# Table loads ahead of their waits, and convolution weights spread by TensorE

## The chip, the cores and the metric

The program runs on all eight cores of one Trainium2 chip. Each core has five engines that take their instructions in the order in which they are written and wait for each other by semaphores: TensorE (PE, matrix products), VectorE (DVE), ScalarE (ACT, functions from tables), GpSimd (POOL) and SyncE (SP), which here issues every transfer. The time is that of the slowest core in microseconds of the device. The kernel before takes 266.93 us, the median of three runs (266.61 to 266.98).

## The reference

Input are 2048 rows of 128 numbers (x) and a 2048x2048 matrix (adj). All is float32. Two residual blocks follow each other:

```
h  = relu(adj @ layernorm(x) @ gcn_w + gcn_b);  h = layernorm(h) * ln_g + ln_b
xc, z = split(h @ w_in)                              # 256 channels each
u  = silu(sum_k shift(xc, 3-k) * conv_w[:, k] + conv_b)   # 4 taps along the rows
dt, B, C = split(u @ w_xp);  dt = softplus(dt @ w_dt + b_dt)
state = exp(dt * A) * state + dt * B * u             # 16 states a channel, along 2048 rows
y  = (state @ C + u * D_skip) * silu(z)
x  = x + y @ w_out
x  = x + mixture(layernorm(x))                       # 8 experts, hidden 341, the best 2 of each row
```

## The kernel before, in words

The scan runs along the rows, so every core computes it for all 2048 rows, turned such that its own 2 tiles of 128 rows lie at the end of chunks. The rows are cut into five chunks (0 to 4) of 256, 384, 384, 512 and 512 rows; chunks 2 and 4 hold the core's own tile, for which y, the experts and the output are computed.

For a chunk k the work goes: `graph` (adj times x, 16 matmuls that add into a PSUM bank, one for each tile of 128 rows of x; `graph:i@k` is matmul i of chunk k), `g` (times gcn_w, after a bias matmul of one row, L370), `turn` (transposes of the normalized rows `h_nrm`), `x:0` and `x:1` (the two halves of the 256 channels: w_in and the four taps in one, L387, with weights `w_tap`), `xp` (L394, gives `xps` with dt, B and C), `dt:0` and `dt:1` (L399), and then the scan: ScalarE's `decay` (L599, exp, into a ring of 3 banks), GpSimd's `drive` (L851), VectorE's `sum` (L742, L745, L751). The matrix `B` goes to memory (`store_b`) and comes back spread over all partitions (`load_b`, `b_row`). `own.*` are the pieces of the own tiles.

The order of the pieces on each engine is written out by hand in the strings `ORDER`: a token `decay:7-12@0` is six pieces. A piece's own code writes its waits, then its instructions. Pieces of different chunks stand mixed in these strings.

`w_tap` is the product of w_in and the convolution's weights, for four taps (`fold`, L677). Its input `conv_wb` is a part of the buffer `c_row`: the 4x256 weights, spread to all 128 partitions by the transfer (L249, L307). `fold` waits for both weight transfers.

ScalarE holds one set of tables at a time. `table(...)` (L498) issues a load (L501) if none of the sets named is in place. The sets are exp with ln, exp with tanh, and silu. In each piece the call stands behind the waits, so that the load takes the piece's first wait with it. There are 18 loads besides the first one (L496).

Of the kernel before, what the change touches and what calls it, by code (L numbers as in the profile page):

```python
# [8 lines left out]
ALU = mybir.AluOpType  # L9
# [52 lines left out]
for first in (0, 4):  # L62
# [8 lines left out]
        load_x:0@0 load_adj:0@0 load_x:1-2@0 load_adj:1@0 load_x:3@0 load_adj:2-3@0 load_adj:0@1 load_cst:0@0 load_adj:1-3@1  # L71
        load_w:0-1@0 load_adj:4-7@1 load_adj:0-3@2 store_b:0@0 load_adj:4-5@2 load_b:0@0 load_adj:6@2 load_b:1@0
# [6 lines left out]
        graph:0-15@0 graph:0@1 g:0@0 graph:1-5@1 turn:0@0 graph:6-7@1 x:0-1@0 graph:8@1 xp:0@0 graph:9-10@1 dt:0-1@0  # L79
# [27 lines left out]
        nm_x:3@0 prep:0@0 graph_rows:0@0 graph_norm:0@0 fold:0@0 top:0@0 q:0@0 dt:0@0 after:0@0 top:1@0 dtu:0@0 q:1@0 dt:1@0  # L107
# [52 lines left out]
def build_kernel(nc, A, out, b_rows, c_rows):  # L160
    with ExitStack() as ctx:
# [9 lines left out]
        def over(ap, shape):  # L171
            return ap.broadcast_to(shape)
# [35 lines left out]
        conv_wb = c_row[:, 0:TAPS * HALVES].rearrange("p (a h) t -> p a (h t)", a=TAPS)  # L208
# [22 lines left out]
        def out_bank(o, e):  # L231
# [8 lines left out]
            act_fade pool_fade act_decay pool_drive dve_drive dve_sum dve_ring pool_state  # L240
# [8 lines left out]
        w_loads = [(weights[:], A["weights"]), (conv_wb, A["conv_w"].partition_broadcast(P))]  # L249
# [102 lines left out]
        def _(pe):  # L352
            def piece(what, i, k):
                T = WIDTH[k]
                if what == "graph":
# [138 lines left out]
        def _(act):  # L494
# [9 lines left out]
            def piece(what, i, k):  # L504
                T, W, b = WIDTH[k], LEAD[k], k % 2
                if what == "a_exp":
                    act.wait_ge(S["ld_cst"], 16)
                    table(EXP_LN, EXP_TANH)
                    act.activation(a_neg[:], a_log, ACT.Exp).then_inc(S["act_a"], 1)
                elif what == "x_rows":  # L510
                    rows = slice(i * XPIECE, (i + 1) * XPIECE)
                    if i == 0:
                        act.wait_ge(S["pool_set"], SETS)
                    act.wait_ge(S["dve_stat1"], i + 1)
                    table(EXP_LN)
# [15 lines left out]
                elif what == "graph_rows":  # L531
                    act.wait_ge(S["dve_statg"], k + 1)
                    table(EXP_LN)
# [14 lines left out]
                elif what == "x":  # L548
                    act.wait_ge(S["pe_x"], 2 * k + i + 1)
# [4 lines left out]
                    table(SILU)  # L554
                    act.activation(u[:, b, i, 0:T], spare(f"x{i}", k)[:, 0:T], ACT.Silu, bias=conv_b[:, i:i + 1]).then_inc(S["act_u"], 1)
                elif what == "xp":
                    act.wait_ge(S["pe_xp"], k + 1)
# [12 lines left out]
                elif what == "ew":  # L570
                    act.wait_ge(S["act_abs"], 2 * k + i + 1)
                    table(EXP_LN, EXP_TANH)
# [4 lines left out]
                elif what == "ln":  # L577
                    act.wait_ge(S["act_low"], 2 * k + i + 1)
                    act.wait_ge(S["dve_top"], 2 * k + i + 1)
                    table(EXP_LN)  # L580
                    act.activation(spare(f"dt{i}", k)[:, 0:T], low[:, i, 0:T], ACT.Ln).then_inc(S["act_ln"], 1)
                elif what == "fade":
                    act.wait_ge(S["dve_after"], 2 * k + 2)
                    if k > 1:
                        act.wait_ge(S["pool_fade"], k - 1)
                    table(EXP_LN, EXP_TANH)
# [15 lines left out]
            def own_piece(what, i, k):  # L602
                if what == "z":
                    act.wait_ge(S["pe_z"], k + 1)
                    table(SILU)
# [10 lines left out]
                elif what == "top_exp":  # L616
                    act.wait_ge(S["dve_top8"], k + 1)
                    act.activation(low_top[:], top[:, 0:1], ACT.Identity, scale=-1.0).then_inc(S["act_neg"], 1)
                    act.wait_ge(S["act_neg"], k + 1)
                    table(EXP_LN, EXP_TANH)  # L620
# [25 lines left out]
        def _(dve):  # L646
            def piece(what, i, k):
# [288 lines left out]
```

## Time and profile before

| | us |
|---|---|
| median of 3 runs | 266.93 |
| lowest, highest | 266.61, 266.98 |
| the profiled execution | 268.13 |
| its span on the slowest core (core 5) | 266.3 |
| spans of cores 0 to 7 | 261.3, 264.1, 261.5, 263.8, 262.5, 266.3, 265.9, 260.0 |
| busy on core 5: PE, DVE, ACT, POOL | 192.7, 195.2, 172.9, 154.5 |

The busy times are of the whole span; which engine sets the pace differs from stage to stage. A row of a timeline gives the start, the duration (of all its instructions, where it has more than one: x8), the engine, the line, the operation and its tiles, and in brackets for how long the engine had been idle and what ended that. A float32 matmul appears as two records, so "x16" at L387 is eight matmuls.

### The profile page before, as it was taken

To read this page: it belongs to the slowest core of one execution; us is meant where nothing else is said; L and a number is where in the kernel's file an instruction comes from. 1 tells how busy PE (TensorE), PEld (TensorE's weight loads), DVE (VectorE), ACT (ScalarE), POOL (GpSimd) and SP (SyncE) were. 2 spreads that over 40 slices of the span, in tenths; PEclk is the share of its full clock that TensorE was granted. 3 is DMA by queue.
4 is the path that set the end of the run, shared out by engine and by line. 5 is a ranking of instruction groups with operands and counts; after the bars stand their busy time and mean duration, and the time that the engine had idled before them with its cause. 6 is when DMAs were issued, how large, how long until landed. Compare 5 with 4: busy or idle time off the path is not lost.

```text
span 266.3 us, 3157 instructions; the slowest of 8 cores (260.0 to 266.3 us)
## 1 busy us (share of the span) xinstructions
PE 192.7 (72%) x724; PEld 120.2 (45%) x724; DVE 195.2 (73%) x637; ACT 172.9 (65%) x329; POOL 154.5 (58%) x99
## 2 busy tenths in 40 slices
PE   0899799995999949999657977106286334467995
PEld 0575555652454413334344433106385113266995
DVE  2612128635934799696799987999999999998455
ACT  2543366999679998976554499997395654630560
POOL 0000004993197997635895579999479999911000
PEclk9999999998699968999975799555599655559999
DMA  6999959994989963999843222632222420000000
GB/s 159 321 292 254 327 168 262 277 345 177 251 195 212 233 214 101 328 211 280 317 165 123 79 80 85 236 141 95 79 82 80 148 89 0 0 1 2 11 0 12
DMA packets 13005, 42.86 MB, mean 161 GB/s; under 512 B 1525, under 2 KB 2117, under 8 KB 12474
## 3 DMA queue, kind: packets, MB, share of 16 engines
q1 hardware_dynamic: 12986, 42.65, 52.9%
q14 instruction: 13, 0.11, 0.2%
q8 instruction: 6, 0.10, 0.2%
HBM read 42.37 MB, written 0.28 MB: 160 GB/s over the span
## 4 chain that ended last, share of the span: by engine, by line
DVE 29%; PE 25%; DMA 17%; ACT 12%; issue 12%; SPq 5%; POOL 1%; ACTq 0%; DVEq 0%; POOLq 0%
DVE drive L742 8%; DMA b_row<-b_rows 7%; PE SPARE L387 7%; DMA c_row<-in_conv_w 7%; PE GRAPH L363 6%; DVE HS L745 6%; ACT RING L599 5%; DVE drive L751 5%; ACT L501 4%; DMA b_rows<-xps 3%; PE GRAPH L483 2%; PE HS L363 2%; SPq L319 2%; DVE after L718 1%; DVE prod L764 1%
## 5 line engine op out<-in xcount | busy, mean ns | idle before, releaser
L851 POOL TENSOR_TENSOR drive<-dtu,b_row 128x768 f32<-128x768 f32 (+2 forms) x80 | 151.3, 1926 | 77.8 <-DMA b_row<-b_rows 53.8
L599 ACT ACTIVATE RING<-after,a_neg 128x512 f32<-128x512 f32 (+2 forms) x160 | 91.6, 598 | 38.6 <-DVE HS L745 29.7
L363 PE MATMUL GRAPH<-adj_sb,xn 128*128 128x512 f32 (+2 forms) x128 | 56.4, 591 | 11.1 <-DMA adj_sb<-in_adj 7.4
L751 DVE SCALAR_TENSOR_TENSOR drive<-RING,drive 128x256 f32<-128x256 f32 (+2 forms) x96 | 49.8, 552 | 18.2 <-ACT RING L599 14.6
L363 PEld LDWEIGHTS GRAPH<-adj_sb,xn 128*128 128x128 f32 x128 | 27.7, 224 | 33.1 <-issue 14.5
L423 PE MATMUL OWNB<-prod,consts 128*128 128x256 f32 x64 | 23.8, 508 | 21.8 <-DVE prod L764 21.8
L742 DVE CUSTOM_DVE_ANT_0 drive<-RING,drive,faded 128x256 f32<-128x256 f32 (+1 forms) x64 | 34.1, 533 | 6.6 <-POOL drive L851 3.7
L387 PE MATMUL SPARE<-h_t,w_tap 128*128 128x384 f32 (+2 forms) x80 | 32.5, 556 | 4.0 <-DVE w_tap L677 1.9
L745 DVE TENSOR_TENSOR_SCAN HS<-RING,state,drive 128x128 f32<-128x128 f32 x64 | 31.5, 492 | 2.3
L501 ACT ACT_TABLE_LOAD x18 | 23.1, 1283 | 11.2 <-PE SPARE L387 8.3
L423 PEld LDWEIGHTS OWNB<-prod,consts 128*128 128x128 f32 x64 | 14.7, 248 | 31.1 <-DVE prod L764 26.2
L387 PEld LDWEIGHTS SPARE<-h_t,w_tap 128*128 128x128 f32 x80 | 16.0, 206 | 20.1 <-issue 12.0
L454 PE MATMUL SPARE<-x_now,w 128*85 128x128 f32 (+1 forms) x64 | 11.2, 330 | 8.4 <-DVE th L806 7.0
L454 PEld LDWEIGHTS SPARE<-x_now,w 128*85 128x85 f32 (+1 forms) x64 | 9.7, 217 | 9.6 <-issue 9.6
L469 PE MATMUL SPARE<-x_now,w 128*128 128x128 f32 (+1 forms) x72 | 12.0, 321 | 2.8 <-DVE hid L818 2.8
L695 DVE SCALAR_TENSOR_TENSOR top_dt<-SPARE,ew 128x384 f32<-128x384 f32 (+2 forms) x10 | 5.8, 578 | 10.1 <-ACT ew L573 10.1
L469 PEld LDWEIGHTS SPARE<-x_now,w 128*128 128x128 f32 (+1 forms) x72 | 11.1, 221 | 3.5 <-issue 3.5
L363 PE MATMUL HS<-adj_sb,xn 128*128 128x384 f32 x32 | 11.5, 493 | 0.0
L764 DVE TENSOR_TENSOR prod<-HS,c_row 128x512 f32<-128x512 f32 x16 | 11.0, 687 | 0.0
L399 PE MATMUL SPARE<-xps,weights 9*128 9x384 f32 (+2 forms) x20 | 8.4, 530 | 1.9 <-ACT xps L565 1.9
L483 PE MATMUL GRAPH<-w,hid 128*128 128x128 f32 (+1 forms) x72 | 9.4, 276 | 0.4 <-DVE out_sb L825 0.4
L818 DVE TENSOR_TENSOR hid<-th,SPARE 128x512 f32<-128x512 f32 (+1 forms) x9 | 6.1, 681 | 4.6 <-ACT th L637 2.4
(131 smaller groups left out, 239.4 us busy)
## 6 DMA issues: line engine op xcount, KB each, us to landing
adj_sb<-in_adj SPq DMA_DIRECT2D x20, 512.0 KB, 10.1
b_row<-b_rows SPq DMA_DIRECT2D x20, 512.0 KB, 3.8
adj_sb<-in_adj SPq DMA_DIRECT2D x16, 384.0 KB, 11.3
b_row<-b_rows SPq DMA_DIRECT2D x16, 384.0 KB, 8.5
w<-in_w SPq DMA_DIRECT2D x2, 1364.0 KB
c_row<-c_rows SPq DMA_DIRECT2D x2, 1024.0 KB, 7.7
xn<-in_x SPq DMA_DIRECT2D x4, 256.0 KB, 6.9
w<-in_w SPq DMA_DIRECT2D x2, 512.0 KB
```

Source lines behind the costliest of these rows:

```text
L363: pe.matmul(GRAPH_OF[k][:, 0:T], xn[:, i, :], src[:, i % PIECE[k], :], start=(i == 0), stop=(i == JT - 1))\
L387: mm = pe.matmul(spare(f"x{i}", k)[:, 0:T], w_tap[:, tap, i * P:(i + 1) * P], h_t[:, k % 2, tap:tap + T], start=(tap == 0), stop=(tap == T ...
L423: mm = pe.matmul(Y, ident, prod[:, (PAIRS * k + i) % PRODS, s].rearrange("p h t -> p (h t)"), start=False, stop=(i == PAIRS - 1 and s == P ...
L454: mm = pe.matmul(banks[i % len(banks)][0:HT[m], s * P:(s + 1) * P], w1[:, col:col + HT[m]], x_now[:], start=True, stop=True)
L469: mm = pe.matmul(banks[i % len(banks)][0:HT[m], s * P:(s + 1) * P], w3[:, col:col + HT[m]], x_now[:], start=True, stop=True)
L483: mm = pe.matmul(out_bank(k, e), hid[0:HT[m], (k * NG + i) % HIDS, s * P:(s + 1) * P], w2[0:HT[m], m, e, :], start=opens, stop=(m == 1), s ...
L501: act.preload_act_table_set(names[0])
L599: act.activation(RING[at % RINGS][:, 0:T], after[:, b, h, 1:T + 1], ACT.Exp, scale=a_neg[:, h, n:n + 1])\
L742: dve.tensor_tensor_reduce(mine[:, 0:W], ring[:, 0:W], mine[:, 0:W], 1.0, faded[:, h, n:n + 1], ALU.mult, ALU.add, accum_out=state[:, h, n ...
L745: dve.tensor_tensor_scan(hs[:, n % PAIR, h, :], ring[:, W:T], mine[:, W:T], state[:, h, n:n + 1], ALU.mult, ALU.add).then_inc(S["dve_ring" ...
L751: dve.scalar_tensor_tensor(mine[:, 0:W], ring[:, 0:W], 1.0, mine[:, 0:W], ALU.mult, ALU.mult, accum_out=into[:, h, n:n + 1]).then_inc(S["d ...
L851: pool.tensor_tensor(drive[:, at % DRIVES, :, 0:T], dtu[:, k % 2, :, 0:T], over(rows[:, i % B_STATES[k], :].unsqueeze(1), [P, HALVES, T]), ...
```

## The change

It has two parts, one for the convolution's weights, one for table loads; the order strings change in three places.

The weights come as one row of 1024 numbers to one partition. TensorE spreads the row with two matmuls of a column of ones by 512 numbers each (`conv:0-1@0`) into the two banks `SPARE`, and `fold` becomes two products of two taps each, which read these banks. The transfers of consts and weights are issued ahead of the tiles of chunk 1.

The calls of `table` stand ahead of the waits in every piece that has one, and `xp` of chunk 0 gets a call of its own.

```diff
 ORDER "sp":
-        load_x:0@0 load_adj:0@0 load_x:1-2@0 load_adj:1@0 load_x:3@0 load_adj:2-3@0 load_adj:0@1 load_cst:0@0 load_adj:1-3@1
-        load_w:0-1@0 load_adj:4-7@1 ...
+        load_x:0@0 load_adj:0@0 load_x:1-2@0 load_adj:1@0 load_x:3@0 load_adj:2-3@0 load_cst:0@0 load_w:0-1@0 load_adj:0-3@1
+        load_adj:4-7@1 ...
 ORDER "pe":
-        graph:0-15@0 graph:0@1 g:0@0 graph:1-5@1 turn:0@0 ...
+        graph:0-15@0 graph:0@1 g:0@0 conv:0-1@0 graph:1-5@1 turn:0@0 ...
 ORDER "dve":
-        ... graph_norm:0@0 fold:0@0 top:0@0 ...
+        ... graph_norm:0@0 fold:0-1@0 top:0@0 ...
-        conv_wb = c_row[:, 0:TAPS * HALVES].rearrange("p (a h) t -> p a (h t)", a=TAPS)
+        conv_row = c_row[0:1].rearrange("p n t -> p (n t)")[:, 0:TAPS * DI]
-        w_loads = [(weights[:], A["weights"]), (conv_wb, A["conv_w"].partition_broadcast(P))]
+        w_loads = [(weights[:], A["weights"]), (conv_row, A["conv_w"])]
 TensorE:
+                if what == "conv":
+                    if i == 0:
+                        pe.wait_ge(S["pool_set"], SETS)
+                        pe.wait_ge(S["ld_w"], 16 * len(w_loads))
+                    pe.matmul(SPARE[i][:], ones_row[:], conv_row[:, i * 512:(i + 1) * 512], start=True, stop=True).then_inc(S["pe_conv"], 1)
-                        pe.wait_ge(S["dve_fold"], 1)
+                        pe.wait_ge(S["dve_fold"], 2)
 VectorE, fold:
-                    dve.wait_ge(S["ld_w"], 16 * len(w_loads))
-                    dve.tensor_tensor(w_tap[:], conv_wb, over(w_in[:, 0:DI].unsqueeze(1), [P, TAPS, DI]), ALU.mult).then_inc(S["dve_fold"], 1)
+                    dve.wait_ge(S["pe_conv"], i + 1)
+                    taps = slice(i * TAPS // 2, (i + 1) * TAPS // 2)
+                    dve.tensor_tensor(w_tap[:, taps, :], SPARE[i][:].rearrange("p (a c) -> p a c", c=DI),
+                                      over(w_in[:, 0:DI].unsqueeze(1), [P, TAPS // 2, DI]), ALU.mult).then_inc(S["dve_fold"], 1)
 ScalarE, x (the same in a_exp, x_rows, graph_rows, ew, ln, fade, decay, own.z, own.top_exp, own.silu):
                 elif what == "x":
+                    table(SILU)
                     act.wait_ge(S["pe_x"], 2 * k + i + 1)
...
-                    table(SILU)
                     act.activation(u[:, b, i, 0:T], spare(f"x{i}", k)[:, 0:T], ACT.Silu, bias=conv_b[:, i:i + 1]).then_inc(S["act_u"], 1)
                 elif what == "xp":
+                    if k == 0:
+                        table(EXP_LN)
                     act.wait_ge(S["pe_xp"], k + 1)
 host:
-        "conv_w": np.asarray(L0_gnn_conv_w).T,
+        "conv_w": np.asarray(L0_gnn_conv_w).T.reshape(1, TAPS * DI),
```

In the rows of the order below a name after "waits" is a semaphore; `ld_adj4` is set by the tile `load_adj:0@1`, the first of chunk 1. Line numbers are those of each file.

TensorE behind the last graph matmul of chunk 0, before:

```order
L363 MATMUL HS<-adj_sb,xn 128x384 [waits ld_adj4]
L370 MATMUL GRAPH<-consts,ones_row 128x256 [waits act_z,pool_set,ld_cst]
L374 MATMUL GRAPH<-consts,z_sb 128x128 x2
L363 MATMUL HS<-adj_sb,xn 128x384 [waits ld_adj4]
L363 MATMUL HS<-adj_sb,xn 128x384 [waits ld_adj5] x2
L363 MATMUL HS<-adj_sb,xn 128x384 [waits ld_adj6] x2
L379 MATMUL GRAPH<-consts,h_nrm 128x128 [waits dve_hn]
```

And now, at the same place:

```order
L368 MATMUL HS<-adj_sb,xn 128x384 [waits ld_adj4]
L375 MATMUL GRAPH<-consts,ones_row 128x256 [waits act_z,pool_set,ld_cst]
L379 MATMUL GRAPH<-consts,z_sb 128x128 x2
L359 MATMUL SPARE<-c_row,ones_row 128x512 [waits ld_w,pool_set]
L359 MATMUL SPARE<-c_row,ones_row 128x512
L368 MATMUL HS<-adj_sb,xn 128x384 [waits ld_adj4]
L368 MATMUL HS<-adj_sb,xn 128x384 [waits ld_adj5] x2
L368 MATMUL HS<-adj_sb,xn 128x384 [waits ld_adj6] x2
L384 MATMUL GRAPH<-consts,h_nrm 128x128 [waits dve_hn]
```

Two matmuls (L359) have come between `g:0@0` and the second graph matmul of chunk 1. `turn:0@0` (L379 before, L384 now) and the x matmuls stand behind them; otherwise the order is the same.

SyncE's transfers from the start of chunk 0's last tiles, the difference:

```order
 L302 DMA xn<-in_x 128x512
 L319 DMA adj_sb<-in_adj 128x1024 x2
-L319 DMA adj_sb<-in_adj 128x768
 L304 DMA consts<-in_consts 128x446
-L319 DMA adj_sb<-in_adj 128x768 x3
 L307 DMA weights<-in_weights 128x1160
-L307 DMA c_row<-in_conv_w 128x1024
-L319 DMA adj_sb<-in_adj 128x768 x8
+L307 DMA c_row<-in_conv_w 1x1024
+L319 DMA adj_sb<-in_adj 128x768 x12
 L322 DMA b_rows<-xps 16x256
 L319 DMA adj_sb<-in_adj 128x768 x2
```

The first 128x768 tile of chunk 1 has moved behind consts, weights and the row, and so have the next three behind the weights; the row's transfer writes 1x1024 instead of 128x1024.

ScalarE from the first silu of chunk 0, before:

```order
L501 ACT_TABLE_LOAD [waits pe_x]
L555 ACTIVATE u<-SPARE,consts 128x256
L555 ACTIVATE u<-SPARE,consts 128x256 [waits pe_x]
L565 ACTIVATE xps<-SPARE,consts 64x128 [waits pe_xp]
L565 ACTIVATE xps<-SPARE,consts 64x128
L569 ACTIVATE ew<-SPARE 128x256 [waits pe_dt]
L501 ACT_TABLE_LOAD [waits act_abs]
```

And now:

```order
L506 ACT_TABLE_LOAD
L560 ACTIVATE u<-SPARE,consts 128x256 [waits pe_x] x2
L506 ACT_TABLE_LOAD
L572 ACTIVATE xps<-SPARE,consts 64x128 [waits pe_xp]
L572 ACTIVATE xps<-SPARE,consts 64x128
L576 ACTIVATE ew<-SPARE 128x256 [waits pe_dt]
L580 ACTIVATE ew<-ew 128x256 [waits act_abs]
```

The first load has lost its wait, which its operation has now; the second has moved from behind the `abs` (L569) to the place ahead of `xps`.

## Rows read from the trace of the kernel before

**Rows 1.** Cores: microseconds from first to last instruction, mean granted TensorE clock.

```profile
core 3: 263.8 us, clock 0.832
...
core 5: 266.3 us, clock 0.839
core 6: 265.9 us, clock 0.820
```

**Rows 2.** Stretches of core 5; columns as in the line ahead of them.

```profile
core 5: us, PE busy (x) PEld busy (x) DVE busy (x) ACT busy (x) POOL busy (x), PEclk, DMA share, GB/s
19.51:26.26 6.75, 6.75 (x25) 3.68 (x23) 1.44 (x6) 2.29 (x7) 0.00 (x0) 1.00 0.95 248
28.25:57.17 28.92, 28.91 (x100) 17.29 (x100) 13.86 (x59) 20.13 (x44) 13.52 (x11) 1.00 0.88 262
65.49:93.55 28.06, 28.06 (x74) 13.38 (x74) 18.20 (x68) 24.23 (x48) 19.59 (x13) 0.89 0.90 218
161.30:240.40 79.10, 36.78 (x161) 27.83 (x159) 76.85 (x213) 52.10 (x87) 66.87 (x34) 0.63 0.25 87
244.33:263.59 19.26, 19.24 (x171) 19.05 (x171) 10.55 (x31) 8.21 (x15) 0.74 (x2) 1.00 0.02 6
```

**Rows 3.** Chain of waits, core 5: start, duration, what.

```profile
9.43 17.52 DMA c_row<-in_conv_w
...
26.97 1.24 DVE w_tap L677
```

**Rows 4.** TensorE of core 5 around the first x matmuls; start, duration, line, idle before.

```profile
19.51 0.81 PE L363 MATMUL HS<-adj_sb,xn 128*128 128x384 f32 x2
...
24.64 0.38 PE L379 MATMUL GRAPH<-consts,h_nrm 128*128 128x128 f32 x2
...
28.25 3.72 PE L387 MATMUL SPARE<-h_t,w_tap 128*128 128x256 f32 x16 [1.93 <-DVE w_tap L677]
```

**Rows 5.** TensorE of core 5: the bias matmul with 512 columns and its successor.

```profile
89.86 1.12 PE L370 MATMUL GRAPH<-consts,ones_row 1*128 1x512 f32 x2
90.91 1.16 PE L374 MATMUL GRAPH<-consts,z_sb 128*128 128x128 f32 x8
```

**Rows 6.** Transfers issued at 6.67 and at 7.21: size, us to landing.

```profile
adj_sb<-in_adj SPq DMA_DIRECT2D x1, 384.0 KB, 12.8
...
adj_sb<-in_adj SPq DMA_DIRECT2D x1, 384.0 KB, 13.5
```

**Rows 7.** TensorE of core 3 (three rows), then of core 6 (one).

```profile
26.57 0.38 PE L379 MATMUL GRAPH<-consts,h_nrm 128*128 128x128 f32 x2
...
28.19 3.69 PE L387 MATMUL SPARE<-h_t,w_tap 128*128 128x256 f32 x16
...
48.37 0.55 PE L379 MATMUL HS<-consts,h_nrm 128*128 128x128 f32 x3 [1.30 <-DVE h_nrm L690]
...
29.81 3.72 PE L387 MATMUL SPARE<-h_t,w_tap 128*128 128x256 f32 x16 [1.18 <-DVE w_tap L677]
```

**Rows 8.** Table loads in the groups by line; ScalarE of core 5, first chunk.

```profile
L501 ACT ACT_TABLE_LOAD x18 | 23.1, 1283 | 11.2 <-PE SPARE L387 8.3
...
31.57 0.92 ACT L555 ACTIVATE u<-SPARE,consts 128x256 f32<-128x256 f32 x2
...
39.68 0.48 ACT L527 COPY z_sb<-HS 128x384 f32<-128x384 f32 x1 [0.50 <-PE HS L363]
```

**Rows 9.** ScalarE of core 5: the relu of the fourth chunk.

```profile
92.11 0.58 ACT L530 ACTIVATE GRAPH<-GRAPH 128x512 f32<-128x512 f32 x1 [0.22 <-PE GRAPH L374]
```

**Rows 10.** Both engines of core 5 around x:0@4, and the last silu loads.

```profile
151.13 1.28 ACT L501 ACT_TABLE_LOAD   x1 [1.01 <-PE SPARE L387]
...
155.16 0.48 DVE L742 CUSTOM_DVE_ANT_0 drive<-RING,drive,faded 128x256 f32<-128x256 f32 x1 [0.47 <-ACT RING L599]
...
161.29 0.69 DVE L751 SCALAR_TENSOR_TENSOR drive<-RING,drive 128x512 f32<-128x512 f32 x1 [1.60 <-ACT RING L599]
...
249.16 1.28 ACT L501 ACT_TABLE_LOAD   x1 [2.36 <-PE SPARE L454]
```

More of the change, by code:

```diff
@@ L78 @@
     "pe": """
-        graph:0-15@0 graph:0@1 g:0@0 graph:1-5@1 turn:0@0 graph:6-7@1 x:0-1@0 graph:8@1 xp:0@0 graph:9-10@1 dt:0-1@0
+        graph:0-15@0 graph:0@1 g:0@0 conv:0-1@0 graph:1-5@1 turn:0@0 graph:6-7@1 x:0-1@0 graph:8@1 xp:0@0 graph:9-10@1 dt:0-1@0
         graph:11-15@1 graph:0-1@2 g:0@1 graph:2-8@2 turn:0@1 graph:9-15@2 x:0-1@1 g:0@2 xp:0@1 dt:0-1@1 turn:0@2 graph:0-3@3
@@ L354, in piece @@
                 T = WIDTH[k]
-                if what == "graph":
+                if what == "conv":
[3 more added lines that the diff above has]
+                    pe.matmul(SPARE[i][:], ones_row[:], conv_row[:, i * 512:(i + 1) * 512], start=True, stop=True).then_inc(S["pe_conv"], 1)
+                elif what == "graph":
                     if i == 0:
@@ L506, in piece @@
                 if what == "a_exp":
+                    table(EXP_LN, EXP_TANH)
                     act.wait_ge(S["ld_cst"], 16)
-                    table(EXP_LN, EXP_TANH)
                     act.activation(a_neg[:], a_log, ACT.Exp).then_inc(S["act_a"], 1)
@@ L531, in piece @@
                 elif what == "graph_rows":
+                    table(EXP_LN)
                     act.wait_ge(S["dve_statg"], k + 1)
-                    table(EXP_LN)
                     act.activation(veg[:, 0:TILES[k]], mvg[:, 0:TILES[k], 1], ACT.Ln, bias=eps[:]).then_inc(S["act_lng"], 1)
@@ L553, in piece @@
                             act.wait_ge(S["pe_y"], OWN.index(k - 2) * (PAIRS + 1) + 1)
-                    table(SILU)
                     act.activation(u[:, b, i, 0:T], spare(f"x{i}", k)[:, 0:T], ACT.Silu, bias=conv_b[:, i:i + 1]).then_inc(S["act_u"], 1)
                 elif what == "xp":
+                    if k == 0:
+                        table(EXP_LN)
                     act.wait_ge(S["pe_xp"], k + 1)
@@ L570, in piece @@
                 elif what == "ew":
+                    table(EXP_LN, EXP_TANH)
                     act.wait_ge(S["act_abs"], 2 * k + i + 1)
-                    table(EXP_LN, EXP_TANH)
                     act.activation(ew[:, i, 0:T], ew[:, i, 0:T], ACT.Exp, scale=-1.0).then_inc(S["act_ew"], 1)
@@ L577, in piece @@
                 elif what == "ln":
+                    table(EXP_LN)
                     act.wait_ge(S["act_low"], 2 * k + i + 1)
                     act.wait_ge(S["dve_top"], 2 * k + i + 1)
-                    table(EXP_LN)
                     act.activation(spare(f"dt{i}", k)[:, 0:T], low[:, i, 0:T], ACT.Ln).then_inc(S["act_ln"], 1)
                 elif what == "fade":
+                    table(EXP_LN, EXP_TANH)
                     act.wait_ge(S["dve_after"], 2 * k + 2)
@@ L585, in piece @@
                         act.wait_ge(S["pool_fade"], k - 1)
-                    table(EXP_LN, EXP_TANH)
                     for h in range(HALVES):
@@ L590, in piece @@
                 elif what == "decay":
+                    table(EXP_LN, EXP_TANH)
                     act.wait_ge(S["dve_after"], 2 * k + 2)
@@ L593, in piece @@
                         act.wait_ge(S["dve_own"], 2 * OWN.index(k) + 2)
-                    table(EXP_LN, EXP_TANH)
                     n, h = divmod(i, HALVES)
@@ L603, in own_piece @@
                 if what == "z":
+                    table(SILU)
                     act.wait_ge(S["pe_z"], k + 1)
-                    table(SILU)
                     act.activation(sz[:, k].rearrange("p h t -> p (h t)"), spare("z", OWN[k])[:, 0:DI], ACT.Silu).then_inc(S["act_z2"], 1)
@@ L616, in own_piece @@
                 elif what == "top_exp":
+                    table(EXP_LN, EXP_TANH)
                     act.wait_ge(S["dve_top8"], k + 1)
@@ L627, in own_piece @@
                     at = k * NG + i
+                    table(*((EXP_TANH, SILU) if k < LAST else (SILU,)))
                     act.wait_ge(S["pe_h1"], at + 1)
```

10 lines of the change are left out of this document (3 added, 7 removed).

## The prediction

> **What bounds the kernel now.** I read the list of cores first. Core 5 ends last at 266.3 us, core 6 at 265.9, core 3 at 263.8 [rows 1]. All eight matter, since a change that helps one and hurts another is judged by the new slowest. The stretches of core 5 come next: from 28.25 to 57.17 TensorE is busy 28.91 of 28.92 us, from 65.49 to 93.55 for 28.06 of 28.06, from 161.3 to 240.4 VectorE for 76.85 of 79.10, and from 244.33 to 263.59 TensorE again for 19.24 of 19.26 [rows 2]. So there are three regimes: TensorE up to about 94 us, VectorE up to 240, TensorE at the tail. Last I read the chain of waits for what starts them: the spread load of the conv weights, 17.52 us from its issue at 9.43, stands in it [rows 3], and in front of the first x matmuls TensorE sits idle 1.93 us for `w_tap` [rows 4]. That gap and the waits ahead of table loads are what the change aims at. A gain counts only if it is not followed by a wait for one of the solid engines.
>
> **The conv weights, on core 5.** The gap closes, but its 2 us are not free. The new piece `conv:0-1@0` stands in TensorE's order after `g:0@0` and ahead of `graph:1-5@1` and `turn:0@0`. Two matmuls from one row to 512 columns are added. The nearest row is the bias matmul of the same shape, 1x512 to 128x512: it takes 1.12 us, and the next operation starts 1.05 after it [rows 5]. Two of them, one behind the other, are 2.10, at most 2.24; nothing covers them, as all of TensorE's work up to 57.17 is behind them. I take 2.10.
> How early could the x matmuls start today without the wait? On core 3, where they do not wait, they start 28.19 - 26.57 = 1.62 us after the transpose [rows 7]. Core 5's transpose is at 24.64 [rows 4], which gives 26.26, against 28.25. So the gap is worth 1.99, and closing it by 2.10 of matmuls moves the x matmuls by +0.11.
> `w_tap` itself now comes as two VectorE products of 128x512 out of PSUM. The one product of today starts at 26.97 and ends at 28.20 [rows 3, 4], 1.23 us; two halves at the same rate end about 1.3 us after `h_nrm`, well ahead of x at 28.4. If each cost double, they would still be there. I count nothing.
>
> **The order of SyncE's queue.** The first tile of the second chunk (`load_adj:0@1`) used to go out ahead of consts, and now stands behind consts (128x446 floats, 223 KB), weights (128x1160, 580 KB) and the row (4 KB). TensorE wants it at 19.51, and `g:0@0` with its chain to `h_t` is queued behind. Today the next tiles, issued 6.67 and 7.21, land 12.8 and 13.5 us later, at 19.5 and 20.7 [rows 6]. In bytes the moved tile will stand 584 KB behind consts, halfway between those two (384 and 768 KB behind), so it lands near 20.1: TensorE is 0.6 us late. The lower end is 0 (it lands in time today, and some slack must be there); the upper end is the later tile, 20.7, so 1.2. I take 0.6. Conv's row and the weights land before it, and the conv matmuls are wanted only after 21.4, so they wait for no data. The 508 KB less in the queue bring later tiles sooner, but TensorE does not wait for tiles from 28.25 to 57.17 [rows 2], so nothing is gained.
> The Trainium skill ("DMA: Bandwidth & Descriptors", section "Queues, rings and completion order") says that on each DMA engine the descriptors of one issuing queue are taken in ring order. By that rule the moved tile has to queue behind the weights, which speaks against this change, and the term is the 0.6. Without the rule, if landing did not follow issue, the tile could land as it does today and the term would be 0. The two landings above, which follow the issue order, agree with the rule.
>
> **The table loads.** There are 18 of them after the start, 1.28 us each; only those with idle time ahead of them can gain, and of their 11.2 us of idle time 8.3 lie at three silus of x [rows 8].
> First, x:0@0. The first silu, at 31.57, comes 1.28 earlier, but the second must await its own matmuls, which end at 31.97 [rows 4]; today it starts at about 32.03, the middle of the two [rows 8]. The x-projection needs both. Gain 0. The load for exp moves up ahead of `xps`, in a wait that is there; `ew:0@0` comes 1.28 earlier, but `z_sb` of the next chunk, which stands ahead of `ew:1@0`, waits for TensorE [rows 8]. Gain 0.
> Second, x:0@2, near 75 us. ScalarE gets 1.28 and loses it again: at 92.11 its relu already waits 0.22 for TensorE [rows 9], which is solid from 65.49 to 93.55 [rows 2]. VectorE and the next transpose stand behind that relu. Gain 0.
> Third, x:0@4 at 151.13 (idle 1.01). Here TensorE is not solid; VectorE is, and it waits 0.47 at 155.16 and 1.60 at 161.29 for ScalarE [rows 10]. All 1.01 could come off. But the last decay of chunk 2 needs a ring slot that VectorE frees after its wait at 155.16, which shrinks by 0.47 only; I count 0.7, between 0.47 and 1.01.
> Fourth, the FFN's silu at 249.16 (idle 2.36, [rows 10]): TensorE is solid from 244.33 to 263.59 and doesn't wait for it. Gain 0.
>
> **The sum.** Core 5: +0.11 + 0.6 - 0.7 = 0.0, so 266.3. The shift of the first part is passed on undiminished, since TensorE, then VectorE, are solid behind it.
> Core 6 waits 1.18 at x [rows 7], so +0.92 + 0.6 - 0.7 = +0.8, to 266.7. Core 3 does not wait at all: +2.10 + 0.6 - 0.6 = +2.1, to 265.9. But core 3 has an idle of 1.30 ahead of the transpose of chunk 1 [rows 7], where VectorE stands behind the first drive, which waits for `b_row`. With 508 KB less in the queue that row may come sooner, and the idle may absorb as much: core 3 264.6 to 265.9 and, if it is the same there, core 6 265.4 to 266.7. The slowest core is 5 or 6 at 266.3 to 266.7, +0.2 on its span. Around the span the profiled execution has 1.8 us (268.13 - 266.3), which makes 268.3; it stands 1.20 above the median of the runs, 266.93. On that median I say 267.1.
>
> **The rivals.**
> (a) Slower: the matmuls are paid where no gap was. Cores without a gap (core 3) pay 2.10 and gain nothing. In the profiled execution those happen to end early; if in the timed ones the slowest core is such a core, or the moved tile is 1.2 late, the sum is +2.10 + 0.6 - 0.7 = +2.0, or +0.11 + 1.2 - 0.5 = +0.8: 267.7 to 268.9. It decides as soon as the gap of the slowest core is under 1.5 us. For it: core 3 and core 6 differ from 5 by just that gap. Against it: the last two cores to end are two with a gap.
> (b) Faster: the tile is not late (0), the load at 151.13 gives all 1.01, and the idle ahead of the transpose absorbs the rest on the cores that have no gap: +0.11 - 1.01 = -0.9, 266.0. For it: the moved tile goes out at the place in time where consts did, and today no tile of chunk 1 is late. Against it: 807 KB more ahead of it cost 2.5 us at the rate at which those tiles land (384 KB in 1.2 us).
> (c) It does what it says in full: the conv matmuls vanish in waits, w_tap's gap goes, and the loads give 1.28 each at x:0@0 and x:0@4: -1.99 - 1.28 - 1.01 = -4.3, 262.6. Against it: from 19.51 to 26.26 TensorE is busy for 6.75 of 6.75 us [rows 2], and they stand within.
>
> **How the numbers follow.** A difference under 0.2% (0.53 us) cannot be told from none here. My forecast, 267.1 with its own range 266.4 to 267.5: 0.41. Rival (a) 0.34, (b) 0.22, (c) 0.03. So faster 0.25, same 0.41, slower 0.34. The range for 8 in 10 runs from (b), 265.8, to most of (a), 268.6.
>
> **What will show it.** Right, if on core 5 the x matmuls start within 1 us of 28.25 with no wait for w_tap ahead of them; if the conv matmuls last about 2.1 us together; if the first HS matmul starts later than 19.51, released by a transfer; if on core 3 the x matmuls start 2 us or more later than now; if the wait of 1.60 at 161 is about 0.9. Wrong, if TensorE shows waits up to 57 us, if the relu at 92 waits for TensorE no longer, or if the conv matmuls take under 1.5 us.

## The result: 1.5% slower

The changed kernel takes 272.13 us (median of 6 runs, 270.91 to 277.97); the kernel before, on the same chip, 267.34. The ratio is 1.0148, with a 95% interval from 1.0109 to 1.0187. The forecast was 267.1 with a range up to 268.6, and both are missed. In one set of four experiments below, most executions, those of the kernel before too, were lengthened by a disturbance of the chip; there I give the times of the few that were not, without an interval, and where a kernel has no clean one its time decides nothing.

The profiled execution took 271.7 us. The list of its cores (span, mean granted clock), against [rows 1]:

```profile
core 0: 266.3 us, clock 0.833
core 1: 263.7 us, clock 0.825
core 2: 264.7 us, clock 0.831
core 3: 269.2 us, clock 0.810
core 4: 267.9 us, clock 0.815
core 5: 261.7 us, clock 0.830
core 6: 269.9 us, clock 0.810
core 7: 265.6 us, clock 0.825
```

Core 6 and core 3 end last now, 4.0 and 5.4 us later than in [rows 1]; core 5, on which the prediction's sum was made, ends 4.6 us earlier. That does not come from the start, where core 5 is 0.65 later. In the kernel before its VectorE waited for GpSimd's drives twice in the middle, 1.87 us at 121.72 and 1.81 at 129.11, and now it doesn't. The second of these waits:

```profile
129.11 0.48 DVE L742 CUSTOM_DVE_ANT_0 drive<-RING,drive,faded 128x256 f32<-128x256 f32 x1 [1.81 <-POOL drive L851]
```

Whether they come and go from run to run or by the transfers in the queue I did not test. The loss is seen on core 6. The timeline of its TensorE (start, duration, instruction; in brackets the idle time ahead):

```profile
21.11 0.91 PE L368 MATMUL HS<-adj_sb,xn 128*128 128x384 f32 x2 [2.18 <-DMA adj_sb<-in_adj]
21.95 0.69 PE L375 MATMUL GRAPH<-consts,ones_row 1*128 1x256 f32 x2
22.58 0.97 PE L379 MATMUL GRAPH<-consts,z_sb 128*128 128x128 f32 x4
23.48 3.78 PE L359 MATMUL SPARE<-c_row,ones_row 1*128 1x512 f32 x4
27.18 6.42 PE L368 MATMUL HS<-adj_sb,xn 128*128 128x384 f32 x10
33.44 0.38 PE L384 MATMUL GRAPH<-consts,h_nrm 128*128 128x128 f32 x2
33.66 1.46 PE L368 MATMUL HS<-adj_sb,xn 128*128 128x384 f32 x4
```

The moved tile is waited for (2.18 us). The two spreading matmuls (L359) take 3.78 us, not 2.1. The ten records of graph:1-5@1 behind them take 6.42 us; in the kernel before they take 3.39 on every core, as on core 6:

```profile
23.73 3.39 PE L363 MATMUL HS<-adj_sb,xn 128*128 128x384 f32 x10
```

The windows of the same core say why (us, TensorE busy, its granted clock, DMA share, GB/s):

```profile
core 6: us, PE busy (x), PEclk, DMA share, GB/s
15.00:20.00 5.00, 3.93 (x19) 1.00 0.95 296
20.00:25.00 5.00, 3.89 (x10) 0.79 0.97 325
25.00:30.00 5.00, 5.00 (x8) 0.50 0.43 153
30.00:35.00 5.00, 5.00 (x13) 0.69 0.56 158
```

From 25 to 30 us TensorE is busy without a pause and is granted 0.50, the lower of its two levels (1.2 GHz). In the kernel before it had 1.00 in each of the last three stretches on every core. The clock fell on six cores of eight (0, 2, 3, 4, 6, 7). On cores 1 and 5 it stayed, and there the five matmuls take 3.49; core 5:

```profile
23.95 3.49 PE L368 MATMUL HS<-adj_sb,xn 128*128 128x384 f32 x10
```

The chain of waits of core 6 now names these pieces (start, duration, what):

```profile
9.61 11.46 DMA adj_sb<-in_adj
...
23.54 3.71 PE SPARE L359 x4
27.25 6.35 PE HS L368 x10
```

x:0@0 starts 5.25 us later on core 6 (35.06, against 29.81 in [rows 7]) and 6.56 later on core 3. Over the eight cores its mean start went from 27.78 to 32.17 us. This mean is my measure in all experiments, since TensorE is solid behind it and all later work shifts with it: graph:0@3 starts 4.3 us later in the mean too. It is read from one execution of each kernel, and the moment at which TensorE is through with chunk 0 differs between executions (20.24 us in the mean before, 19.43 now), so differences well under 1 us say little.

So three causes offer themselves: the idle time ahead of the late tile (G), the spreading matmuls themselves (M), and the hoisted table loads. G and M both have their plain price, and either could have brought the clock down.

### The profile page after: what moved, and what is told of

It is laid out like the page before. It is cut to its first block, busy times and chain, and to the rows that moved or that the text cites. A ratio compares the mean times of both kernels' runs of the same rounds, so it can differ in the third digit from the quotient of the medians.

```text
span 269.9 us, 3171 instructions; the slowest of 8 cores (261.7 to 269.9 us)
## 1 busy us (share of the span) xinstructions
PE 198.3 (73%) x728; PEld 121.7 (45%) x728; DVE 195.5 (72%) x638; ACT 172.9 (64%) x329; POOL 154.6 (57%) x99
## 4 chain that ended last, share of the span: by engine, by line
PE 31%; DVE 30%; issue 12%; ACT 8%; POOL 8%; DMA 7%; SPq 3%; ACTq 0%; POOLq 0%; DVEq 0%
POOL drive L859 8%; PE GRAPH L368 7%; PE SPARE L392 7%; DVE drive L750 7%; DVE drive L759 6%; DVE HS L753 5%; PE HS L368 4%; DMA adj_sb<-in_adj 4%; ACT RING L606 3%; DMA b_row<-b_rows 3%; ACT L506 2%; PE GRAPH L488 2%; DVE top_sum L796 2%; DVE prod L772 2%; SPq L302 2%
## 5 line engine op out<-in xcount | busy, mean ns | idle before, releaser
L368 PE MATMUL GRAPH<-adj_sb,xn 128*128 128x512 f32 (+2 forms) x128 | 53.1, 561 | 12.6 <-DMA adj_sb<-in_adj 8.2
L368 PEld LDWEIGHTS GRAPH<-adj_sb,xn 128*128 128x128 f32 x128 | 25.6, 207 | 33.8 <-issue 14.2
L392 PE MATMUL SPARE<-h_t,w_tap 128*128 128x384 f32 (+2 forms) x80 | 33.3, 567 | 2.2 <-DVE after L726 1.6
L392 PEld LDWEIGHTS SPARE<-h_t,w_tap 128*128 128x128 f32 x80 | 16.3, 210 | 18.3 <-issue 12.8
L368 PE MATMUL HS<-adj_sb,xn 128*128 128x384 f32 x32 | 14.7, 602 | 2.2 <-DMA adj_sb<-in_adj 2.2
L474 PEld LDWEIGHTS SPARE<-x_now,w 128*128 128x128 f32 (+1 forms) x72 | 11.2, 222 | 3.5 <-issue 3.5
L368 PEld LDWEIGHTS HS<-adj_sb,xn 128*128 128x128 f32 x32 | 7.0, 234 | 8.9 <-issue 4.6
L488 PE MATMUL GRAPH<-w,hid 128*128 128x128 f32 (+1 forms) x72 | 10.3, 293 | 0.4 <-DVE out_sb L833 0.4
L488 PEld LDWEIGHTS GRAPH<-w,hid 128*128 128x128 f32 (+1 forms) x72 | 9.5, 207 | 0.6 <-DVE out_sb L833 0.6
```

Of the source, the lines that this page charges most:

```text
L368: pe.matmul(GRAPH_OF[k][:, 0:T], xn[:, i, :], src[:, i % PIECE[k], :], start=(i == 0), stop=(i == JT - 1))\
L474: mm = pe.matmul(banks[i % len(banks)][0:HT[m], s * P:(s + 1) * P], w3[:, col:col + HT[m]], x_now[:], start=True, stop=True)
L488: mm = pe.matmul(out_bank(k, e), hid[0:HT[m], (k * NG + i) % HIDS, s * P:(s + 1) * P], w2[0:HT[m], m, e, :], start=opens, stop=(m == 1), s ...
```

## The experiments

The diffs show only the lines that carry the argument. They are against the changed kernel, unless another one is named.

**The table loads alone.** All of the convolution part is undone:

```diff
-        load_adj:2-3@0 load_cst:0@0 load_w:0-1@0 load_adj:0-3@1
+        load_adj:2-3@0 load_adj:0@1 load_cst:0@0 load_adj:1-3@1 load_w:0-1@0
-        graph:0@1 g:0@0 conv:0-1@0 graph:1-5@1
+        graph:0@1 g:0@0 graph:1-5@1
```

> Only the table loads stand ahead of their waits (with the one of xp in chunk 0); weights, transfers and fold as before. My theory: the loads are the good half of the change. On every core the silu of x:0@4 follows its matmuls at once, and the decays behind it end 0.65 us earlier; x:0@2's load gains nothing. Spans 0.5 to 1.2 us below those of before, 0.2 to 0.4% faster. Rival: VectorE's wait of 1.6 us for chunk 3's first decay is as long in the changed kernel as before, so the loads gain nothing at the end: within 0.1%.

Measured: 0.9997 (0.9964 to 1.0029). I ran the same kernel once more for a narrower answer:

> The table loads alone once more, the same kernel as in the first experiment, for a narrower interval. If the 0.65 us at x:0@4 reaches the end: 0.998. If it is lost on the way or in the choice of the slowest core: 1.000 within 0.2%.

Measured: 1.0023 (0.9969 to 1.0078). The loads bring nothing that the time can tell, and cost nothing; neither interval is narrow enough to exclude the 0.7 us (0.3%) that I had counted. These two runs show one more thing: w_tap's wait is not harmless either. On core 7 of the first one:

```profile
22.75 1.46 PE L363 MATMUL HS<-adj_sb,xn 128*128 128x384 f32 x4
28.41 5.41 PE L387 MATMUL SPARE<-h_t,w_tap 128*128 128x256 f32 x16 [4.21 <-DVE w_tap L678]
```

The x matmuls take 5.41 us behind that gap, against 3.72. But core 4 of the same run waited 3.02 us and kept 3.72, so a gap of about 3 us does not always bring the clock down.

**The convolution part alone.** The loads are back behind their waits:

```diff
                 elif what == "x":
-                    table(SILU)
                     act.wait_ge(S["pe_x"], 2 * k + i + 1)
...
+                    table(SILU)
```

> Only the convolution part (row, spreading matmuls, fold in two, transfers of consts and weights first); table loads behind their waits as before. My theory: the whole loss is here, and it is larger than the change's own by what the loads give: 1.5 to 2.1% slower. TensorE waits 0.4 to 2.2 us for the first tile of chunk 1, and on most cores the granted clock in 20 to 30 us is 0.5 to 0.8. Rival (the loads cause a part of the loss, by what they set free earlier): under 1.3% slower.

Measured: 1.0179 (1.0119 to 1.0240). No part of the loss is missing here, and none was seen with the loads alone. Mean start of x:0@0: 32.80 us.

**The tile ahead of consts again**, the rest as changed. This takes away the gap and keeps the spreading:

```diff
-        load_adj:2-3@0 load_cst:0@0 load_w:0-1@0 load_adj:0-3@1
+        load_adj:2-3@0 load_adj:0@1 load_cst:0@0 load_w:0-1@0 load_adj:1-3@1
```

> The changed kernel, but the first tile of chunk 1 is issued ahead of consts again (weights and row still ahead of the three next tiles). Theory G (the gap): TensorE does not wait for that tile, and the clock stays at its full level in 20 to 30 us on all cores; the spreading matmuls cost 2.0 us, x:0@0 starts 2.0 us later than before on cores without a wait for w_tap and about as before on the others; the time is between 0.3% faster and 0.6% slower. Theory M (the one-row matmuls themselves): the clock still falls to half behind them on several cores, graph:1-5@1 lasts 5 to 6 us instead of 3.4, and the time is 1.0% slower or more.

Measured: 1.0084 (1.0051 to 1.0116); mean start 29.86 us. The tile is in time on seven cores of eight. Yet the clock falls on seven of eight, as on core 5:

```profile
20.27 0.81 PE L368 MATMUL HS<-adj_sb,xn 128*128 128x384 f32 x2
21.00 0.70 PE L375 MATMUL GRAPH<-consts,ones_row 1*128 1x256 f32 x2
21.63 0.71 PE L379 MATMUL GRAPH<-consts,z_sb 128*128 128x128 f32 x4
22.27 1.98 PE L359 MATMUL SPARE<-c_row,ones_row 1*128 1x512 f32 x4
24.18 5.18 PE L368 MATMUL HS<-adj_sb,xn 128*128 128x384 f32 x10
```

There is no bracket on any row: TensorE never paused, and the ten records behind the spreading still take 5.18. G can't be all of it. The time lies between what the two theories had said; it is the clock that decides.

**The tile late, without spreading matmuls.** Table loads hoisted, the weights spread by the transfer as before, but consts and weights ahead of chunk 1's tiles. Against the kernel with the table loads alone:

```diff
-        load_adj:2-3@0 load_adj:0@1 load_cst:0@0 load_adj:1-3@1 load_w:0-1@0
+        load_adj:2-3@0 load_cst:0@0 load_w:0@0 load_adj:0-3@1 load_w:1@0
```

> Table loads as in the change; the convolution weights as before (spread by the transfer, no spreading matmuls), but consts and the large weights are issued ahead of all tiles of chunk 1, the spread load behind them. So the first tile is late and no one-row matmuls of 512 columns stand there. Theory G: TensorE idles 0.4 to 2.2 us ahead of the tile, and the clock then falls to half on several cores; 0.5% slower or more. Theory M: the same idle, but full clock; x:0@0 waits for w_tap as before, and the time is within 0.4% of before.

Measured: 1.0049 (1.0005 to 1.0094); mean start 29.71 us. The wait for the tile differs by core. Where it was 1.55 to 3.23 us (five cores), the clock fell; where it was 0.56 to 0.89 (three cores), it stayed. Core 6, then core 5:

```profile
21.87 1.65 PE L363 MATMUL HS<-adj_sb,xn 128*128 128x384 f32 x2 [3.23 <-DMA adj_sb<-in_adj]
23.45 1.22 PE L370 MATMUL GRAPH<-consts,ones_row 1*128 1x256 f32 x2
24.59 1.22 PE L374 MATMUL GRAPH<-consts,z_sb 128*128 128x128 f32 x4
25.61 4.87 PE L363 MATMUL HS<-adj_sb,xn 128*128 128x384 f32 x10
```

```profile
19.45 0.91 PE L363 MATMUL HS<-adj_sb,xn 128*128 128x384 f32 x2 [0.80 <-DMA adj_sb<-in_adj]
...
21.46 3.39 PE L363 MATMUL HS<-adj_sb,xn 128*128 128x384 f32 x10
```

So the gap alone does it too. The interval of the time reaches into both theories; the traces decide.

**Why the spreading brings the clock down: one row against all rows.** Both kernels are the kernel before with two matmuls added behind g:0@0 that nobody reads, and nothing else. The second only fills the array: its operands have 128 rows instead of one.

```diff
 # one row
+    pe.matmul(SPARE[i][:], ones_row[:], xn[0:1, 4 * i:4 * i + 4, :].rearrange("p a d -> p (a d)"), start=True, stop=True)
 # all rows
+    pe.matmul(SPARE[i][:], xn[:, 0, :], xn[:, 4 * i:4 * i + 4, :].rearrange("p a d -> p (a d)"), start=True, stop=True)
```

> The kernel before, with all its loads and waits as they were, and two matmuls more behind g:0@0, from one row (1x128, 1x512) to 128x512, whose results nobody reads; no transfer, no order of SyncE and no other engine changes. Theory M (matmuls that use one row of the array bring the clock down): on most cores TensorE's clock falls to the lower level behind them and graph:1-5@1 takes about 5.2 us instead of 3.39 with no idle time ahead; cores with a w_tap gap hide some of it, the slowest does not: time +2 to +4 us, 269 to 271. Rival G (only idle time ahead brings it down): clock stays at 1.00, graph:1-5@1 stays 3.4 us, time +0.5 to +2.1 us, 267.5 to 269.

> As the kernel with two extra one-row matmuls, but the extra matmuls use all 128 rows (128x128, 128x512 to 128x512): the same columns, the same place. If it is the empty rows that count (theory M): the two take the same 2.0 us, the clock stays at 1.00, graph:1-5@1 stays at 3.4 us, and the time is 1.5 to 2 us below the one-row kernel's. Rival (it is fp32 matmuls of this width, or the time they take, whatever their rows): clock and time as with one row.

Measured: with one row 269.7, 270.0, 270.5 and 272.3 us; with all rows 267.0 and 268.3; the kernel before 266.9. Core 3 with one row, then core 3 with all rows:

```profile
22.86 2.26 PE L356 MATMUL SPARE<-xn,ones_row 1*128 1x512 f32 x4
25.05 6.56 PE L365 MATMUL HS<-adj_sb,xn 128*128 128x384 f32 x10
```

```profile
18.63 1.88 PE L356 MATMUL SPARE<-xn 128*128 128x512 f32 x4
20.35 3.39 PE L365 MATMUL HS<-adj_sb,xn 128*128 128x384 f32 x10
```

With one row the clock fell on five cores of eight; on each of them TensorE shows no idle time in the 8 us ahead of the matmuls. With all rows it fell on none, and the ten records take 3.39 everywhere. The times are few, but the traces are plain: what brings the clock down is not two more matmuls, but two matmuls that leave 127 of 128 rows empty. The row in the trace looks no different from a busy engine; only `1*128 1x512` tells it. A single one-row matmul need not do it: the bias matmuls of the kernel before (L370, one row, 384 columns, 0.91 us) stand alone, and from 39 to 60 us its clock is 1.00 on all eight cores. Mean start of x:0@0: 30.56 and 28.61 us. The Trainium skill ("TensorE: Matmul & The Clock Gate", section "Why this matters for your kernels") says that a matmul over 32 rows takes the same time as one over all 128. Here that nearly holds for one row in the direct cost, 1.98 us at full clock against 1.88 with all rows; what differs is what the matmuls behind pay.

**All rows in the changed kernel, with the tile first and with the tile late.** The spreading now multiplies 128x128 ones by a c_row that is zero except for its first row; the row's transfer waits until GpSimd has zeroed it.

```diff
-        ones_row = sb("ones_row", [1, P])
+        ones_all = sb("ones_all", [P, P])
+        ones_row = ones_all[0:1]
+                    pool.memset(conv_rows, 0.0).then_inc(S["pool_zero"], 1)
-                    pe.matmul(SPARE[i][:], ones_row[:], conv_row[:, i * 512:(i + 1) * 512], ...)
+                    pe.matmul(SPARE[i][:], ones_all[:], conv_rows[:, i * 512:(i + 1) * 512], ...)
```

> The changed kernel with load_adj:0@1 ahead of consts, and the row spread with all 128 rows: c_row's 1024 columns are zeroed on GpSimd ahead of the row's transfer, and the ones are 128x128. The result is the same. Theory (rows of the array that stand empty bring the clock down; idle time ahead of a late tile too): with neither there, the clock stays at 1.00 between 20 and 30 us on all cores, graph:1-5@1 takes 3.4 us, the two matmuls 1.9 us; x:0@0 starts about 1.7 us earlier than in the one-row kernel with the tile first; time 0.5 to 0.8% below that one's, 1.000 to 1.004 of the kernel before. Rival (the fall has another cause in the changed kernel, such as the moved transfers): the clock falls as before, graph:1-5@1 5.2 us, 1.008.

Measured: 1.0007 (0.9979 to 1.0034); mean start 27.77 us; clock 1.00 on all cores from 20 to 35 us. If the clock stays, it is not for what the rows hold, as 127 of them are zero. Core 3, the slowest:

```profile
20.45 0.81 PE L372 MATMUL HS<-adj_sb,xn 128*128 128x384 f32 x2
...
22.36 1.88 PE L363 MATMUL SPARE<-c_row,ones_all 128*128 128x512 f32 x4
24.08 3.39 PE L372 MATMUL HS<-adj_sb,xn 128*128 128x384 f32 x10
```

> The changed kernel in its own order of transfers (the tile behind the weights), with all 128 rows in the spreading matmuls. Theory: the idle time ahead of the late tile (0.4 to 2.2 us) is still there and still brings the clock down on the cores where it is 1.5 us and more, but not where it is under 1; the two matmuls take 1.9 us where the clock is full; time between the changed kernel (1.0148) and the other all-rows kernel, near 1.008. Rival (only empty rows count once the tile is under 2 us late): clock 1.00 everywhere, time above the other all-rows kernel by the idle time alone, 1.002 to 1.006.

Measured: 1.0145 (1.0069 to 1.0221); mean start 30.19 us. That is slower than I expected, but the interval, from four executions, still holds the 1.008. The clock fell on three cores, those that had waited 1.46, 2.60 and 2.73 us for the tile, and stayed on the five that waited up to 1.18. Core 4:

```profile
21.21 0.91 PE L372 MATMUL HS<-adj_sb,xn 128*128 128x384 f32 x2 [2.73 <-DMA adj_sb<-in_adj]
...
23.98 3.62 PE L363 MATMUL SPARE<-c_row,ones_all 128*128 128x512 f32 x4
27.39 4.27 PE L372 MATMUL HS<-adj_sb,xn 128*128 128x384 f32 x10
```

Such a core can set the end though five others are well: core 4 ended last in this execution. The four kernels together, ratio of the times and mean start of x:0@0 (27.78 in the kernel before):

| | tile late | tile first |
|---|---|---|
| spread from one row | 1.0148, 32.17 us | 1.0084, 29.86 us |
| spread over all rows | 1.0145, 30.19 us | 1.0007, 27.77 us |

Both have to be mended before the loss is gone. In the mean start each is worth about 2 us with the other one present (32.17 - 29.86 = 2.3 for the tile, 32.17 - 30.19 = 2.0 for the rows). Counted from the moment at which TensorE is through with chunk 0, which takes out that this moment differs between executions, the four means are 12.73 and 10.61 us (one row, tile late and first), 10.69 and 8.71 (all rows): again 2.1 and 2.0. The times agree for the tile; for the rows they show the gain only with the tile first, as 1.0148 and 1.0145 with the tile late are too uncertain to tell.

**The spreading behind graph:6-7@1**, tile first, one row:

```diff
-        g:0@0 conv:0-1@0 graph:1-5@1 turn:0@0 graph:6-7@1 x:0-1@0
+        g:0@0 graph:1-5@1 turn:0@0 graph:6-7@1 conv:0-1@0 x:0-1@0
```

> The changed kernel with the first tile of chunk 1 ahead of consts as in the third experiment, and the two one-row matmuls moved behind graph:6-7@1, directly ahead of x:0@0. Theory M: graph:1-5@1 is back at 3.4 us at full clock; the fall moves to x:0-1@0 (3.7 us each now, up to 5.4), and w_tap's products (1.3 us) now stand open between conv and x:0@0 as idle time of about 1.5 us; time 0.9 to 1.4% above the kernel before, no better than with the tile alone put first (1.008). Rival (the fall belongs to the moment at which chunk 1 begins, not to the one-row matmuls): graph:1-5@1 still takes 5.2 us.

Its times, 273.1 to 278.0 us, decide nothing. The fall moved with the matmuls, as expected: on core 0

```profile
25.89 1.98 PE L359 MATMUL SPARE<-c_row,ones_row 1*128 1x512 f32 x4
28.66 5.41 PE L392 MATMUL SPARE<-h_t,w_tap 128*128 128x256 f32 x16 [0.79 <-DVE w_tap L684]
```

It fell on five cores (0, 2, 4, 6, 7), and graph:1-5@1 ran at full clock. The products open a gap of 0.79 us, where I had said 1.5.

**The spread load two tiles earlier**, with table loads hoisted and no spreading matmuls, as a try to shorten w_tap's wait. Against the kernel with the table loads alone:

```diff
-        load_adj:0@1 load_cst:0@0 load_adj:1-3@1 load_w:0-1@0 load_adj:4-7@1
+        load_adj:0@1 load_cst:0@0 load_adj:1@1 load_w:0-1@0 load_adj:2-3@1 load_adj:4-7@1
```

> Table loads ahead of their waits as in the changed kernel, conv weights spread by the transfer as before, but weights and spread load issued two tiles earlier (behind load_adj:1@1). If w_tap's wait is what the x matmuls lack, and tiles 2 and 3 of chunk 1 have slack: x:0@0 starts with no wait for w_tap, on cores that had one of 1 to 2 us that much earlier, and the time is 0.3 to 0.7% below the kernel before, 265 to 266. Rival: tiles 2 and 3 come late instead (graph:2@1 or 4@1 wait 1 us and more), or the cores without that wait set the end: no change, within 0.2%.

Measured: 268.4, 271.5 and 272.2 us; only the first is clean, against 266.9 before. The gain did not come, and the first rival is what the trace shows: w_tap is waited for nowhere, but the tile behind it is, on seven cores, on four of them for over 1 us, on core 0 for 4.57:

```profile
26.42 2.60 PE L363 MATMUL HS<-adj_sb,xn 128*128 128x384 f32 x4 [4.57 <-DMA adj_sb<-in_adj]
```

Here what went first in the queue made something else late.

**The spreading where TensorE has nothing to do.** The row becomes SyncE's first transfer, the spreading TensorE's first work; the other transfers stand as in the kernel before, without the 508 KB.

```diff
-        load_x:0@0 load_adj:0@0 load_x:1-2@0
+        load_w:1@0 load_x:0@0 load_adj:0@0 load_x:1-2@0
-        load_cst:0@0 load_w:0-1@0 load_adj:0-3@1
+        load_adj:0@1 load_cst:0@0 load_adj:1-3@1 load_w:0@0
-        graph:0-15@0 graph:0@1 g:0@0 conv:0-1@0 graph:1-5@1
+        conv:0-1@0 graph:0-15@0 graph:0@1 g:0@0 graph:1-5@1
-                        pe.wait_ge(S["ld_w"], 16 * len(w_loads))
+                        pe.wait_ge(S["ld_row"], 16)
 VectorE, fold:
+                    dve.wait_ge(S["ld_w"], 16)
```

> The changed kernel with the row as SyncE's very first transfer and the two spreading matmuls (from one row, as in the changed kernel) as TensorE's very first work, ahead of graph:0@0; load_adj:0@1 and consts where they were before, the weights behind load_adj:3@1 as before. Before its first matmul TensorE is idle for 7.4 to 9.5 us for x and adj in the kernel before. Theory: the row (4 KB) lands by about 4 us, the two matmuls (2.0 us at full clock, 4 us at half) end by 8 us, and stand wholly in that idle time; x:0@0 waits for nothing but h_t (w_tap is ready as soon as the weights are there), the clock stays at 1.00 from 20 to 30 us as nothing with one row stands there and the tile is in time. So x:0@0 starts about 1 us earlier in the mean over cores than in the kernel before (which waits up to 2 us for w_tap on half of them), and 0.3 to 0.6% are gained: ratio 0.994 to 0.998. Rival 1: the cores without a w_tap wait set the end: 0.999 to 1.001. Rival 2: the row in front of x delays the first loads, or its matmuls end after 8 us: graph:0@0 starts up to 1 us later, 1.002 to 1.004.

Measured: 0.9930 (0.9898 to 0.9962), a median of 265.41 us against 267.59 before: faster than both kernels, and a little more than the 0.6% at which the expectation ended. TensorE of core 6:

```profile
2.32 3.75 PE L359 MATMUL SPARE<-c_row,ones_row 1*128 1x512 f32 x4 [2.32 <-DMA c_row<-in_conv_w]
8.35 3.75 PE L368 MATMUL GRAPH<-adj_sb,xn 128*128 128x256 f32 x8 [2.28 <-ACT xn L526]
...
24.30 3.39 PE L368 MATMUL HS<-adj_sb,xn 128*128 128x384 f32 x10
...
29.14 3.69 PE L392 MATMUL SPARE<-h_t,w_tap 128*128 128x256 f32 x16
```

The spreading takes 3.75 us, the duration that it had at the lower clock level (3.78 on core 6 of the changed kernel, granted 0.50); the profile's own column gives 1.00 for this first stretch, so the level is read from the duration alone. It costs nothing, since TensorE then waits 2.28 us more for x, and 1.83 us or more on every core. There is no bracket at L392: w_tap is ready (only core 3 still waits, 0.18 us). The mean start of x:0@0 is 26.86 us, 0.92 earlier than before, 5.3 earlier than in the changed kernel. That is less than the 0.7% (1.9 us) of the time. A likely reason, not tested: w_tap came when the queue brought it, however early TensorE was. From the end of chunk 0 to x:0@0 it was 7.54 us in the mean in the kernel before, 8.60 and 8.72 in the two executions with the table loads alone, whose chunk 0 ended earlier, and it is 6.79 now.

## Why the prediction was wrong

- **The spreading matmuls.** The direct cost was well sized: 1.91 us from start to start on core 5 (22.04 to 23.95), where I had taken 2.10. The step that failed is the one behind it: "two of them are 2.10, nothing covers them" took it for granted that the matmuls behind them run at the clock they had. On core 6 the clock made these two cost 3.70 and graph:1-5@1 3.0 us more. The sum had no term for the clock, no rival named it, and "what will show it" did not ask for it. That is why the range missed. From the first HS matmul to x:0@0 it is 8.97 us on cores 1 and 5, 13.91 on core 3 and 13.95 on core 6; the difference is the clock's, 4.9 and 5.0 us there and 2.5 in the mean over the eight. Without it x:0@0 would stand at 29.81 on core 3 and at 30.08 on core 6 (my estimate from these figures), 1.6 and 0.3 us later than before, where the forecast had 2.7 and 1.5 ahead of what the loads give back.
- **The late tile.** The mechanism was right (the tile queues behind consts and weights and is waited for), and on core 5 so was the landing: 20.1 forecast, 19.9 seen. The size was not: 0.6 with bounds 0 and 1.2, against idle times of 0.36 to 2.18 us, 1.26 in the mean. I took the lateness against core 5's start of 19.51. Core 6 of the changed kernel would have had its first HS matmul at 21.11 - 2.18 = 18.93. When TensorE gets there differs by up to 3 us from core to core, as the starts in the kernel before would have shown (18.55 to 21.82). The ring order of the Trainium skill ("DMA: Bandwidth & Descriptors", section "Queues, rings and completion order"), which I had weighed against the change, is borne out by the third experiment: issued first, the tile is in time on seven cores.
- **Core 5's sum.** On core 5, where the clock stayed, x:0@0 moved by +0.65 (28.25 to 28.90); the forecast was +0.11 + 0.6 = +0.71. The agreement is in part luck: the tile was waited for 0.97 us, not 0.6, but TensorE was through with chunk 0 at 18.96 instead of 19.51. And it was the wrong core: the end is set by the slowest of eight, the clock fell on six, and the two slowest were among them. Nor did core 5's span follow, 4.6 us shorter where 0.0 was forecast. Core 3 was forecast at +2.1 and moved by 6.56.
- **w_tap's products.** Two, 1.28 us together, done by 25.8 on core 5, three us ahead of x. Right; w_tap is waited for on no core.
- **The load at x:0@4.** On core 6 the decay before the load and VectorE's product behind it stood 11.78 us apart and now stand 11.13: 0.65 gained, 0.7 forecast. But the wait that went is the first of the two, 0.51 us there (the one of 155.16 in [rows 10]); the second one, said to shrink from 1.60 to 0.9, is still 1.55 (1.56 on core 5). Core 6:

```profile
153.60 1.28 ACT L506 ACT_TABLE_LOAD   x1
...
164.13 0.69 DVE L759 SCALAR_TENSOR_TENSOR drive<-RING,drive 128x512 f32<-128x512 f32 x1 [1.55 <-ACT RING L606]
```

  The idle time ahead of all 18 loads is 0.3 us now, against 11.2 in [rows 8]: the hoisting does what it says. Of what it is worth in time the two runs show nothing beyond their uncertainty.
- **Rival (a)**, slower with 0.34, came nearest: it had the place (matmuls paid where no gap was, a late tile) and the sign, and a price of 2.0 us at most, where the ratio of 1.0148 is 4.0 us and the medians differ by 4.8 (272.13 - 267.34). Its objection, "the last two to end are two with a gap", was no shield, as the order of the cores changes from run to run.
- **The signs that were named.** Of the five under "Right", four came: on core 5 x:0@0 within 1 us and without a wait for w_tap, the conv matmuls 1.98 us there, the first HS matmul at 19.93 behind a transfer, core 3 over 2 us later. Only the wait of 1.60 did not shrink. All four are true of a forecast that missed by 5 us, since none looks at the clock or at the matmuls behind the new ones.
- **Without the fall of the clock the size of the forecast holds.** The kernel with the tile first and all rows filled measures 1.0007; the forecast of 267.1 on 266.93 was 1.0006. That is luck in part, as this kernel has no late tile, for which the forecast had 0.6 us, and as no run shows the 0.7 us that it took off for the loads.

What stays open: which core's clock falls. Behind one row it fell on 5 to 7 cores of 8, and of two cores with gaps of 3.02 and 3.05 us ahead of x one kept its clock and the other did not. What decides between them was not looked for.

## What to carry to other kernels

Price a change of TensorE's work twice: what the new instructions take, and what the matmuls behind them take at the lower clock level if the new ones leave most rows empty or open a gap. Where all cores have to finish, take the bounds from the worst core's timeline, not from that of the slowest one in a single profile. Work that depends on nothing but a small transfer belongs in the idle time at the start of the program, where here it was free even at half the speed; put there, with the tile's transfer back in its old place, the same two matmuls went with a gain of 0.7% instead of a loss of 1.5%.

## What the runs showed of the hardware

A busy TensorE can be granted the lower clock: 5.00 of 5.00 us busy at 0.50, behind two matmuls with one row each (core 3 of the kernel before with these two added, TensorE without idle time since 13.61 us). The same two with 128 rows left it at 1.00 on all eight cores, and so did the spreading over all rows with the tile first, though all rows but one hold zeros. One-row bias matmuls that stand alone (0.91 us) left it at 1.00.

Idle time brings it down too. In the two kernels with a late tile and no one-row spreading, the eight cores that waited 1.46 to 3.23 us ahead of the first HS matmul all lost the full clock behind it, the eight that waited up to 1.18 us kept it. Ahead of x:0@0 the picture is mixed: gaps of 1.93 and 1.96 us in the kernel before [rows 4] and of 2.68, 2.97 and 3.02 us later left the clock at 1.00, gaps of 1.89, 3.05, 3.76 and 4.21 us did not.
